# A gate copy, a routing product and group 1's scores take other places in the order of a fused recurrent, expert and low-rank kernel

**Profile.** The page is one execution under the profiler, slowest core; times in us unless marked ns, Lnnn a source line. Parts: engine busy times, 40 slices in busy tenths (PEclk is TensorE's granted clock), DMA queues, the critical chain, the costliest instruction groups (busy, mean ns, idle before and its releaser), DMA issues.

```text
span 262.4 us, 2851 instructions
## 1 busy us (share of the span) xinstructions
PE 238.5 (91%) x860; PEld 150.8 (57%) x860; DVE 168.3 (64%) x426; ACT 161.1 (61%) x285; POOL 38.3 (15%) x38
## 2 busy tenths in 40 slices
PE   8979799985999889989899889989899889989994
PEld 7577446554665555647465555646565456647652
DVE  1899949398656773855847764865847765943353
ACT  1673668744576666777576667677576667634651
POOL 2002042121110203011110213011110111000000
PEclk9979979995899999999999999999999999999999
DMA  5940053000800270006300280006400280035002
GB/s 183 349 175 2 1 212 135 1 0 5 317 3 1 79 309 2 0 26 220 141 1 4 67 320 0 0 2 205 182 0 1 67 323 0 0 116 246 2 1 80
DMA packets 7199, 24.81 MB, mean 95 GB/s; under 512 B 1168, under 2 KB 2576, under 8 KB 5008
## 3 DMA queue, kind: packets, MB, share of 16 engines
q1 hardware_dynamic: 6752, 24.38, 25.5%
q10 hardware_dynamic: 432, 0.25, 0.3%
HBM read 22.40 MB, written 2.23 MB: 94 GB/s over the span
## 4 chain that ended last, share of the span: by engine, by line
PE 56%; DVE 24%; ACT 12%; issue 4%; DMA 2%; POOL 0%; DVEq 0%; ACTq 0%
PE bank L850 16%; PE bank L812 8%; PE bank L744 7%; PE bank L746 7%; PE bank L745 7%; PE bank L768 5%; ACT L228 4%; DVE log_cum L416 4%; DVE forget_norm L410 3%; DVE scaled_cum L421 3%; DVE h_shared L529 3%; PE bank L819 3%; DVE hidden L428 2%; PE bank L750 2%; ACT scaling L259 2%
## 5 line engine op out<-in xcount | busy, mean ns | idle before, releaser
L744 PE MATMUL bank<-x_hi,w_hi 128*128 128x512 f32 x128 | 68.7, 537 | 0.6 <-DVE inp_cand L442 0.2
L850 PE MATMUL bank<-h_gated,w_down 128*128 128x512 f32 x128 | 62.0, 598 | 5.8 <-DVE h_gated L539 5.8
L539 DVE TENSOR_TENSOR h_gated<-bank,gates 128x512 f32<-128x512 f32 x64 | 42.9, 685 | 19.4 <-ACT bank L284 18.6
L284 ACT ACTIVATE bank<-bank 128x512 f32<-128x512 f32 x64 | 35.8, 591 | 30.5 <-PE bank L746 29.7
L745 PE MATMUL bank<-x_hi,w_lo 128*128 128x512 f32 x128 | 51.3, 401 | 0.0
L746 PE MATMUL bank<-x_lo,w_hi 128*128 128x512 f32 x128 | 51.3, 401 | 0.0
L228 ACT ACT_TABLE_LOAD x34 | 43.6, 1283 | 1.3 <-PEq L967 0.7
L850 PEld LDWEIGHTS bank<-h_gated,w_down 128*128 128x128 f32 x128 | 23.6, 189 | 21.8 <-issue 10.2
L744 PEld LDWEIGHTS bank<-x_hi,w_hi 128*128 128x128 f32 x128 | 24.7, 193 | 18.0 <-issue 9.8
L280 ACT ACTIVATE silu<-bank 128x512 f32<-128x512 f32 x32 | 18.5, 597 | 25.0 <-PE bank L746 19.2
L529 DVE SCALAR_TENSOR_TENSOR h_shared<-silu,bank 128x512 f32<-128x512 f32 x32 | 21.3, 679 | 17.9 <-ACT silu L280 17.8
(11 more groups left out here) (95 smaller groups left out, 245.5 us busy)
## 6 DMA issues: line engine op xcount, KB each, us to landing
gates<-gate_dram SPq DMA_DIRECT2D x16, 1024.0 KB, 6.1
out_T<-out_sb SPq DMA_DIRECT2D x7, 256.0 KB, 2.0
x_all<-in_xT SPq DMA_DIRECT2D x1, 1280.0 KB, 9.6
u_in<-in_uD SPq DMA_DIRECT2D x8, 128.0 KB, 3.2
x_all<-in_xT SPq DMA_DIRECT2D x3, 256.0 KB, 4.1
w_raw<-in_r1T SPq DMA_DIRECT2D x1, 512.0 KB, 6.1
w_down<-in_r2T SPq DMA_DIRECT2D x1, 512.0 KB, 7.0
w_raw<-in_s1T SPq DMA_DIRECT2D x1, 256.0 KB, 5.1
```

The source lines that it names most:

```text
L284: nc.scalar.activation(UP[e][:], UP[e][:], ACT.Gelu).then_inc(gelu_ready, 1)
L539: tt(h_gated[k % NH][:], UP[e][:], gates[g % 2][:, e * N:(e + 1) * N], ALU.mult).then_inc(h_gated_ready, 1)
L744: nc.tensor.matmul(out, w_hi[:, w, :], hi, start=True, stop=False)
L850: nc.tensor.matmul(ACC[:], w_down[:, SU + e, :], h_gated[k % NH][:], start=False, stop=(e == E - 1))\
```

**Timings so far.**

- median of 3 runs: 264.52 us (263.24 to 265.6)
- profiled execution: its own time: 264.65 us
- profiled execution: span: 262.4 us
- TensorE matmuls: 238.5 us busy, 91% of the span
- VectorE: 168.3 us busy, 64%
- ScalarE: 161.1 us busy, 61%
- of that, table loads: 34, 43.6 us together, 1283 ns each
- GpSimd: 38.3 us busy, 15%
- granted TensorE clock: 0.972 of full speed

**Task.**

```python
# 1: gated recurrence over the positions, in log space
f, i = sigmoid(x @ W_f.T + b_f), sigmoid(x @ W_i.T + b_i)
total = f + i + EPS
new_info = (i / total) * (x @ W_h.T + b_h)
log_cum = cumsum(log(f / total + EPS))
x = x + cumsum(exp(log_cum[-1] - shifted(log_cum)) * new_info) + exp(log_cum) * cond
# 2: 2 shared experts (silu) and 8 routed ones (gelu), gates of the top 2
s = sigmoid(concat(x, cond) @ W_router.T)
gates = top 2 of (s + bias), normalized by their sum
shared = sum_e (silu(x @ s_w1[e].T) * (x @ s_w3[e].T)) @ s_w2[e].T
routed = sum_e (gelu(x @ r_w1[e].T) @ r_w2[e].T) * gates[:, e]
x = x + (shared / 2 + routed) / 4
# 3: linear layer with a low-rank part of its own for each sequence
x = x + gelu(x @ W.T + fc_bias + (x @ v / 128) @ u.T / 16 + cond)
# 4: mask by cond < 0.8; where no feature is kept, the one of the token index
x = x + mask * x
```

**Change tried.** On VectorE `gates_out(g + 1)` goes from behind `expert(g, 5)` to behind `expert(g, 7)`. On TensorE `route(g + 1)` goes from ahead of `shared_down(g, 1)` to behind it, and group 0's `transpose_gates(0)` to behind `gates_pre(2)`. ScalarE computes group 1's scores after the fifth gelu of group 0 with two table loads around them, and VectorE takes group 1's routing between group 0's last experts. In the prologue the token indices have a semaphore of their own and are waited for later, ScalarE makes the high part of the shared weights, and GpSimd's second sum of gates waits for the low part of group 0's residual. The splitting of the routed weights goes between group 0's shared products.

```diff
             act.dma_start(small[:], small_in).then_inc(small_loaded, 16)
-            act.dma_start(tok_i[:], itok.partition_broadcast(128)).then_inc(small_loaded, 16)
-            act.wait_ge(small_loaded, 32)
+            act.dma_start(tok_i[:], itok.partition_broadcast(128)).then_inc(tok_loaded, 16)
+            act.wait_ge(small_loaded, 16)
...
             retentions(0)
+            act.wait_ge(s1_loaded, 16)
+            act.wait_ge(s3_loaded, 16)
+            nc.scalar.activation(w_hi[:, W1:WR, :], w_raw[:, W1:WR, :], ACT.Copy).then_inc(shared_split, 1)
             scalings(0)
...
-                if g == 1:
-                    load_table("sigmoid_and_others")
-                    scores(1)
...
+                    if e == 4 and g == 0:
+                        load_table("sigmoid_and_others")
+                        scores(1)
+                        load_table("gelu_and_others")
...
+            pool.wait_ge(x1_lo_ready, 1)
             gate_total(1)
...
-            dve.wait_ge(small_loaded, 32)
+            dve.wait_ge(small_loaded, 16)
...
-            link(nc.vector.tensor_copy(tok_f[:], tok_i[:]))
-            nc.vector.tensor_scalar(hit_a[:], tok_f[:], index[:, 0:1], None, ALU.is_equal)
-            link(nc.vector.tensor_scalar(hit_b[:], tok_f[:], index[:, 1:2], None, ALU.is_equal))
-            link(tt(hit_a[:], hit_a[:], hit_b[:], ALU.add))
...
-            link(tt(hit_b[:], all_zero[:], hit_a[:], ALU.mult))
-            link(tt(gain[:], hit_b[:], keep[:], ALU.max))
-            nc.vector.tensor_scalar(gain[:], gain[:], 1.0, None, ALU.add).then_inc(keep_ready, 1)
-            dve.wait_ge(keep_ready, 3)
-            assert setup[0] == SETUP_STEPS, setup
+            dve.wait_ge(tok_loaded, 16)
+            link(nc.vector.tensor_copy(tok_f[:], tok_i[:]))
+            nc.vector.tensor_scalar(hit_a[:], tok_f[:], index[:, 0:1], None, ALU.is_equal)
+            link(nc.vector.tensor_scalar(hit_b[:], tok_f[:], index[:, 1:2], None, ALU.is_equal))
+            link(tt(hit_a[:], hit_a[:], hit_b[:], ALU.add))
             dve.wait_ge(cond_routed, 1)
             nc.vector.tensor_copy(route_cond[:], bank[2][:, 0:B * E]).then_inc(route_cond_ready, 1)
-            dve.wait_ge(route_cond_ready, 1)
-            dve.wait_ge(s1_loaded, 16)
-            dve.wait_ge(s3_loaded, 16)
-            nc.vector.tensor_copy(w_hi[:, W1:WR, :], w_raw[:, W1:WR, :]).then_inc(shared_split, 1)
             normalize(0)
...
             def first_step():
                 top_first(0)
                 one_first(0)
                 shared(0, 0)
+                routed_high()
                 top_second(0)
+                shared(0, 1)
+                routed_low()
                 one_second(0)
-                shared(0, 1)
+                shared(0, 2)
                 chosen_sum(0)
-                shared(0, 2)
                 chosen_inverse(0)
+                shared(0, 3)
                 chosen_gates(0)
-                shared(0, 3)
                 gates_out(0)
...
-                for e in range(E):
-                    expert(0, e)
-                    if e == 5:
-                        route_logits(1)
-
-            def second_gates():
+                expert(0, 0)
+                expert(0, 1)
+                expert(0, 2)
+                expert(0, 3)
+                route_logits(1)
+                expert(0, 4)
                 top_first(1)
-                normalize(2)
                 one_first(1)
                 top_second(1)
-                retention(2)
-                residual2(0)
-                effective(1)
+                expert(0, 5)
                 one_second(1)
+                expert(0, 6)
                 chosen_sum(1)
+                expert(0, 7)
                 chosen_inverse(1)
                 chosen_gates(1)
-                gates_out(1)
+                mask_gain()
 
             def step(g):
                 nxt = g + 1 < GROUPS
+                if nxt:
+                    normalize(g + 1)
+                    retention(g + 1)
+                residual2(g - 1)
+                effective(g)
                 if g == 1:
-                    second_gates()
-                else:
-                    if nxt:
-                        normalize(g + 1)
-                        retention(g + 1)
-                    residual2(g - 1)
-                    effective(g)
+                    gates_out(1)
...
                 expert(g, 5)
-                if nxt:
-                    gates_out(g + 1)
                 expert(g, 6)
                 expert(g, 7)
+                if nxt:
+                    gates_out(g + 1)
...
                 shared_down(g, 0)
+                shared_down(g, 1)
                 if g >= 1 and nxt:
                     route(g + 1)
+                if g + 2 < GROUPS:
+                    gates_pre(g + 2)
                 if g == 0:
                     transpose_gates(0)
-                shared_down(g, 1)
-                if g + 2 < GROUPS:
-                    gates_pre(g + 2)
                 shared_down(g, 2)
                 shared_down(g, 3)
                 for e in range(5):
                     up(g, e)
+                if g == 0:
+                    route(1)
                 for e in range(E):
                     expert_down(g, e)
                     if e + 5 < E:
                         up(g, e + 5)
-                    if e == 3 and g == 0:
-                        route(1)
```

More of the change, by code:

```diff
@@ L127, in build @@
         wg_loaded, small_loaded, consts_loaded = sem("wg_loaded"), sem("small_loaded"), sem("consts_loaded")
+        tok_loaded = sem("tok_loaded")
         s1_loaded, s3_loaded, r1_loaded = sem("s1_loaded"), sem("s3_loaded"), sem("r1_loaded")
@@ L621, in _, with routed_high, routed_low, mask_gain @@
             tt(x1_lo[0][:], x1[0][:], x1_hi[0][:].bitcast(F32), ALU.subtract).then_inc(x1_lo_ready, 1)
+            candidates(1)
+            dve.wait_ge(route_cond_ready, 1)
             route_logits(0)
-            candidates(1)
             effective(0)
[L625 to L629, removed]
+            def routed_high():
+                dve.wait_ge(r1_loaded, 16)
+                nc.vector.tensor_copy(w_hi[:, WR:UPS, :], w_raw[:, WR:UPS, :]).then_inc(routed_split, 1)
+            def routed_low():
+                dve.wait_ge(routed_split, 1)
+                tt(w_lo[:, WR:UPS, :], w_raw[:, WR:UPS, :], w_hi[:, WR:UPS, :].bitcast(F32), ALU.subtract)\
+                    .then_inc(routed_split, 1)
+            def mask_gain():
+                link(tt(hit_b[:], all_zero[:], hit_a[:], ALU.mult))
+                link(tt(gain[:], hit_b[:], keep[:], ALU.max))
+                nc.vector.tensor_scalar(gain[:], gain[:], 1.0, None, ALU.add).then_inc(keep_ready, 1)
+                dve.wait_ge(keep_ready, 3)
+                assert setup[0] == SETUP_STEPS, setup
             def first_step():
@@ L710, in step @@
                 expert(g, 5)
+                expert(g, 6)
+                expert(g, 7)
                 if nxt:
                     gates_out(g + 1)
-                expert(g, 6)
-                expert(g, 7)
             first_step()
@@ L789, in shared_up @@
                 elif s == 1:
-                    pe.wait_ge(*((setup_step, SETUP_STEPS - 2) if g == 0 else (h_gated_ready, E * (g - 1) + 7)))
+                    pe.wait_ge(*((setup_step, 3) if g == 0 else (h_gated_ready, E * (g - 1) + 7)))
                 elif s == 2:
@@ L896, in _ @@
             pe.wait_ge(pool_ready, 1)
-            keep_clock(11)
+            keep_clock(10)
             pe.wait_ge(wg_loaded, 16)
```

**Outcome.** Change in run time: -4.7%.

The changed kernel took 250.97 us (median of 4 runs, 250.83 to 254.31), the kernel before 264.45 us beside it. The ratio is 0.9528, with a 95% interval of 0.9488 to 0.9568: 4.7% faster (the two medians alone give 0.949). The profiled execution of the changed kernel took 250.83 us, with a span of 249.0 us.

The account below looks back on a forecast made before the run. The prediction took the recurrence through normalization and ScalarE's logarithm to set the loop, with TensorE waits beside it. Its terms, 4.5 + 2.1 + 3.0 - 1.0 + 1.0 = 9.6 us, gave 254.9 us, between 250.5 and 259.0 us.

Parts of the forecast that it names:

- the two mechanisms of the loop: From group 2 on: gate copy behind the last tile, 4.5 us, and routing one product later, 2.1 us.
- the recurrence: Chain into the next group through normalization and ScalarE's retention logarithm; said to shorten the loop by 0.75 us a group.
- Gate copy: Loop: copy behind the last gated tile lets normalization and the retention logarithm start earlier, 0.75 us in six groups, 4.5 us.
- Routing product: Loop: routing one down product later fills about 0.43 us of TensorE's 0.98 us residual wait, in five groups 2.1 us.
- The turn to group 1: Group 1's scores amid group 0's gelus remove the 2.93 us TensorE idle ended by its gates' transpose: 3.0 us.
- One microsecond given back: Group 0: one more table load and routing between its last tiles cost about 1 us.
- Prologue: Starts earlier, its first sigmoid no longer waiting for token indices; 1.0 us net, as group 0's gate copy follows more TensorE work.

**Why the prediction was right.**

The prediction was 254.9 us, between 250.5 and 259.0 us, and 250.97 us came out. The direction and the two mechanisms of the loop were right. The sum was 9.6 us and should have been 13.5 us by the two medians: three of its terms were too small, and two of 1.0 us each, one lost and one gained, did not come. The result lies only 0.5 us inside the lower end of the range, so it is partly luck that the range held.

The main cause of the gain is the loop over the groups: a turn fell from 29.73 to 28.00 us, which makes 9.9 us over the groups. It fell because VectorE's normalization of the next group no longer stands behind a copy that waits for TensorE's transpose (0.88 us), and because routing no longer keeps a shared down product waiting behind it (0.86 us). With the copy moved alone the kernel took 259.52 us, with the routing product moved alone 259.74 us, beside 263.83 us for the kernel before, and in neither did the other wait grow. With the copy behind the gated tiles but TensorE's transpose moved behind the last gated product, TensorE waited for no tile, normalization was held 1.44 us, and the kernel took 255.41 us instead of 250.97 us: it is the recurrence that sets the turn.

*Gate copy, 4.5 us by 0.75 us in six groups.* With the copy behind the last gated tile, normalization and the logarithm behind it were to start earlier. The mechanism was right. The prediction took ScalarE's idle time of 0.76 us before the logarithm as the limit; the stretch from ScalarE's table load to VectorE's scan became 0.88 us shorter. The 0.76 us are gone in full, and the logarithm now starts 0.09 us before the recorded end of the output copy ahead of it (111.06 against 111.15 us). The turn from group 6 to group 7 gave 1.25 us, so the term made about 5.6 us.

*Routing product, 2.1 us by 0.43 us in five groups.* One more shared down product ahead of routing was to fill part of TensorE's wait for the new residual. This term was mis-sized by half. The prediction read a row of four matmul instructions with 1.88 us as two down products, rightly, and then counted one product as a quarter of it instead of half. One product takes 0.86 us in the chain, the wait was 0.98 us, and the turn became 0.86 us shorter behind the routing, 4.3 us in five turns.

*The turn to group 1, 3.0 us.* Group 1's scores amid group 0's gelus were to remove an idle time of TensorE. The prediction took the 2.93 us idle time before the transpose of group 1's gates as the whole price. The stretch from group 1's low-rank product to its first gated product became 4.19 us shorter: 2.18 us less idle (the 2.93 us are gone, and a wait of 1.06 us behind a silu is new), and 2.01 us less for the same 74 matmul instructions, at a granted clock of 1.00 instead of 0.86. With group 1's scores and routing alone put back where they were the kernel took 254.75 us, 3.8 us more. What the idle time costs behind itself, by the clock, is a term that the prediction's sum does not have.

*One microsecond given back for the table load and the routing between group 0's tiles.* It wasn't: with group 1's scores and routing put back, group 0 ended at 53.02 us against 53.26 us. TensorE had five up products ahead of the gelus, and in the changed kernel it was busy in the whole of 44 to 53 us, so the two loads amid the gelus held no product.

*Prologue, 1.0 us net.* This step failed. The prologue, up to group 0's low-rank product, became 1.91 us shorter, and group 0 took 2.24 us longer, so nothing was left. 1.88 of the 2.24 us were lost by VectorE's normalization of group 1, which came at 32.80 us, where it came at 32.83 us before. ScalarE had its factor ready at 30.10 us; in the kernel before that was at 32.80 us. But VectorE's queue was late: ahead of normalization it has group 0's gates, of which one small instruction took 1.19 us instead of 0.16 us, the same split of the routed weights as before (1.22 us for its low part), now between the gates, and four waits of 1.39 us together, where the kernel before shows none. The prediction's reason for a small net, that group 0's gate copy comes behind more TensorE work, was not what held it: TensorE stood idle 1.00 us for the gates before it transposed them. Behind normalization TensorE idled 3.71 us for a sigmoid at the end of that recurrence, and its clock fell to 0.50. With the low part of the split behind the gates, normalization came 1.26 us earlier, but the time was the same within its noise, 251.11 us, and in the profiled execution the clock stayed at 0.50 from 40 to 48 us. What an earlier normalization is worth at the full clock stays open, and no run takes the prologue's edits one by one.

**What to carry to other kernels.**

In a loop over groups with several engines, follow the chain once around and read which engine's queue it passes through: an instruction that waits for another engine costs what stands behind it in its own queue, even where the waiting engine isn't busy. A wait is best filled with work that is due anyway and needs nothing new, but count first how many instructions of a row make one piece of that work: here two made one product, 0.86 us. Where TensorE idles, look up the granted clock of the stretch behind it (here 0.50 behind idle times of 1.94 and 2.93 us) and add what that stretch loses, and don't count a shorter prologue before it's clear what the first group then waits for.

**What the runs showed of the hardware.**

A VectorE instruction on 128x4 elements took 1.19 us in the changed kernel, where it took 0.16 us before: it started at 30.28 us, 0.10 us behind a GpSimd product of 1.26 us that ran until 31.44 us, and ended at 31.47 us. In the kernel before, a normalization that started at 52.85 us, 0.01 us behind such a product, took 1.80 us instead of 0.69 us. Where normalization came first, at 110.02 us in the changed kernel, it took its 0.69 us, and the GpSimd product that started at 110.06 us took 1.78 us. The Trainium skill says on its page "SBUF — State Buffer", section "SBUF: two separate sides", that VectorE and GpSimd share a pair of ports as an exclusive lock and the loser blocks for the whole instruction; these rows agree.

In the kernel with the split moved behind the gates TensorE was busy in the whole of 42 to 48 us and was granted 0.50 of its clock all the while; in the changed kernel the clock was back at 1.00 by 44 us. The two kernels differ little in their order there; TensorE's idle times ahead of it were 3.71 and 0.18 us in the changed kernel and 3.31 and 0.59 us in the other. That these tenths of a microsecond made the difference is not shown.
